# Graph layer with mixture of experts: a deeper node program, its weights loaded in the edge stage, and neighbour lists stored in four groups

### What does this kernel compute?

```python
xn = layernorm(x)
def coo_sum(rows, cols, a, b):                 # 206250 edges
    return zeros.at[rows].add(relu(a[rows] + b[cols]))
m1 = coo_sum(src, dst, xn @ W1_1 + b1_1, xn @ W2_1 + b2_1)
m2 = coo_sum(dst, src, xn @ W1_2 + b1_2, xn @ W2_2 + b2_2)
gnn = relu(xn @ Wr + br + concat([m1, m2]) @ Wo + bo)
x = x + gnn + linear_attention(xn)             # 4 heads, k and v normalised, kv = k^T v / S
h = layernorm(x)                               # gate: logits = h @ gate_w + gate_b, top 1 of 8
x = x + nan_to_num(expert_ffn(h, top1(softmax(logits)), capacity=977) * prob)
```

### What does the change do?

The projection stores the neighbour lists as four groups of 13, 12, 12 and 12 blocks from SyncE's queue, each 8 steps after its VectorE work began; VectorE does two blocks a step from steps 18, 25, 32 and 39. The buffers of the node stage's weights and biases are allocated for the whole kernel, and are loaded in the edge stage; `rank` and `ones` of the routing stage are filled at the start of the projection. In `nodes` the normalisation, the transpose behind it, the stores and the gate come one tile later. Buffers are shared to make room: `wq` and `wo` of the attention lie in the place of Wo, `kpart` in `sq`, a wide temporary in the bias rows, and four of the experts' scratch tiles in `x_sb`.

```diff
+        nw = NodeWeights()
+        nw.wo = sb(ctx, "wo", [128, 4, D])
+        nw.gw = sb(ctx, "gw", [128, 2, NE])
+        nw.rows = sb(ctx, "brows", [128, 4 * D])
...
@@ project
+    GROUP = (0, 13, 25, 37, NH)
+    START = (18, 25, 32, 39)
...
@@ project, block.sync
             for s in range(TT):
+                for g in range(4):
+                    if s == START[g] + 8:
+                        sp.wait_ge(s_nb, GROUP[g + 1])
+                        sp.dma_start(tabs.gather[GROUP[g] * 128:GROUP[g + 1] * 128, 2 * D:GW]
+                                     .rearrange("(h l) d -> l h d", l=128),
+                                     nbl[:, GROUP[g]:GROUP[g + 1], :, :].rearrange("p h r e -> p h (r e)").bitcast(F32)
+                                     ).then_inc(s_nbst, 16)
                 sp.wait_ge(s_gc, s + 1)
                 for r in SPLIT:
                     sp.dma_start(rows_g[r, s:s + 1, :], gs[r, s % 4:s % 4 + 1, :]).then_inc(s_stg[s % 4], 16)
+            sp.wait_ge(s_nbst, 16 * 4)
@@ project, block.scalar
-            act.wait_ge(s_nb, NH)
-            act.dma_start(tabs.gather[0:NH * 128, 2 * D:GW].rearrange("(h l) d -> l h d", l=128),
-                          nbl[:, :, :, :].rearrange("p h r e -> p h (r e)").bitcast(F32)).then_inc(s_zst, 16)
-            act.wait_ge(s_zst, 16 * 4)
+            act.wait_ge(s_zst, 16 * 3)
@@ project, block.vector
+            for e in range(NE):
+                V.memset(nw.rank[:, 0, e:e + 1], float(NE - e)).then_inc(s_tail, 1)
+                V.memset(nw.rank[:, 1, e:e + 1], float(e * CP)).then_inc(s_tail, 1)
+            V.memset(nw.ones[:, :], 1.0).then_inc(s_tail, 1)
...
-                if s == GATHER0 + NH // 2 + 1:
-                    dve.wait_ge(s_nbg, 16 * NH)
-                for _i in range(4):
-                    if s > GATHER0 + NH // 2 and h < NH:
-                        V.scalar_tensor_tensor(nbl[:, h, :, :], nbg[:, h, :, 1, :], node[:, h:h + 1],
-                                               nbg[:, h, :, 0, :], ALU.is_equal, ALU.mult).then_inc(s_nb, 1)
-                        h += 1
+                for g in range(4):
+                    size = GROUP[g + 1] - GROUP[g]
+                    if s == START[g]:
+                        dve.wait_ge(s_nbg[g], 16 * size)
+                    for h in range(GROUP[g] + 2 * (s - START[g]), min(GROUP[g] + 2 * (s - START[g]) + 2, GROUP[g + 1])):
+                        if s >= START[g]:
+                            V.scalar_tensor_tensor(nbl[:, h, :, :], nbg[:, h, :, 1, :], node[:, h:h + 1],
+                                                   nbg[:, h, :, 0, :], ALU.is_equal, ALU.mult).then_inc(s_nb, 1)
@@ edges, block.sync
             sp.wait_ge(s_flag, 11)
+            sp.dma_start(nw.gw[:, :, :], a["L0_ffn_gate_w"].rearrange("(k p) n -> p k n", p=128)).then_inc(nw.s_w, 16)
+            for dst, name, n in ((nw.bh[:, 0, :], "L0_gnn_bo", D), (nw.bh[:, 1, :], "L0_gnn_br", D),
+                                 (nw.bm, "L0_mix_bo", D), (nw.bg[:, :], "L0_ffn_gate_b", NE)):
+                sp.dma_start(dst, a[name].unsqueeze(0).to_broadcast([128, n])).then_inc(nw.s_w, 16)
...
+            sp.wait_ge(s_fold, 2)
+            sp.dma_start(nw.wo[:, :, :], a["L0_gnn_Wo"].rearrange("(k p) n -> p k n", p=128)).then_inc(nw.s_w, 16)
@@ nodes, block.sync
-            sp.dma_start(wo[:, :, :], a["L0_gnn_Wo"].rearrange("(k p) n -> p k n", p=128)).then_inc(s_w, 16)
-            sp.dma_start(gw[:, :, :], a["L0_ffn_gate_w"].rearrange("(k p) n -> p k n", p=128)).then_inc(s_w, 16)
-            for dst, name, n in ((bh[:, 0, :], "L0_gnn_bo", D), (bh[:, 1, :], "L0_gnn_br", D),
-                                 (bm[:, :], "L0_mix_bo", D), (bg[:, :], "L0_ffn_gate_b", NE)):
-                sp.dma_start(dst, a[name].unsqueeze(0).to_broadcast([128, n])).then_inc(s_w, 16)
@@ nodes, block.vector
                 if live(s - 1):
-                    link = residual(s - 1, 1 - b, (c - 1) % 4)
-                    normalise(s - 1, 1 - b, (c - 1) % 4, link)
-                if live(s - 3):
-                    dve.wait_ge(s_gate, s - 2)
-                    nc.vector.tensor_tensor(logits[0:P, bass.ds(s - 3, 1), :], p_g[0:P, 1 - b:2 - b, 0:NE],
+                    residual(s - 1, 1 - b, (c - 1) % 4)
+                if live(s - 2):
+                    normalise(s - 2, b, (c - 2) % 4)
+                if live(s - 4):
+                    dve.wait_ge(s_gate, s - 3)
+                    nc.vector.tensor_tensor(logits[0:P, bass.ds(s - 4, 1), :], p_g[0:P, b:b + 1, 0:NE],
                                             bg[0:P, :].unsqueeze(1), ALU.add).then_inc(s_lg, 1)
-            pipeline(dve, step, TT, 1, TT + 2, 3, 4)
+            pipeline(dve, step, TT, 1, TT + 3, 4, 4)
@@ nodes, block.scalar (the copy of p_xT and the four stores; the square root stays at s - 1)
-                t = s - 1
+                t = s - 2
@@ nodes, block.tensor (the transpose of the normalised tile, then the gate)
-                t = s - 1
+                t = s - 2
...
-                t = s - 2
+                t = s - 3
@@ route, block.vector
-            for e in range(NE):
-                link(V.memset(rank[:, 0, e:e + 1], float(NE - e)))
-                link(V.memset(rank[:, 1, e:e + 1], float(e * CP)))
-            link(V.memset(ones[:, :], 1.0))
```

More of the change, by code:

```diff
@@ L79, in graph_moe_kernel @@
         keep = sb(ctx, "keep", [128, TT, D])
+        nw = NodeWeights()
+        nw.wo = sb(ctx, "wo", [128, 4, D])
+        nw.gw = sb(ctx, "gw", [128, 2, NE])
+        nw.rows = sb(ctx, "brows", [128, 4 * D])
+        nw.bh = nw.rows[:, 0:2 * D].rearrange("p (k d) -> p k d", k=2)
+        nw.bm = nw.rows[:, 2 * D:3 * D]
+        nw.bg = sb(ctx, "bg", [128, NE])
+        nw.rank = sb(ctx, "rank", [128, 2, NE])
+        nw.ones = sb(ctx, "ones", [128, 128])
+        nw.s_w = sem("n_w")
         with ExitStack() as scope:
@@ L96, in graph_moe_kernel @@
             ix.ww = sb(scope, "ww", [128, 2, 2 * D])
-            project(nc, a, sem, sb, ps, tabs, ident, upper, pcol_i, pcol, x_sb, keep, ix)
-            edges(nc, a, sem, sb, ps, tabs, msum, ident, x_sb, keep, ix)
+            project(nc, a, sem, sb, ps, tabs, ident, upper, pcol_i, pcol, x_sb, keep, nw, ix)
+            edges(nc, a, sem, sb, ps, tabs, msum, ident, x_sb, keep, nw, ix)
             general(nc, sem, sb, ps, tabs, msum, ident, upper, pcol, keep, ix)
@@ L107, in graph_moe_kernel @@
         ex = Expert(a, sem, sb, ctx)
-        nodes(nc, a, ex, sem, sb, ps, tabs, msum, ntab, ident, x_sb, logits, out)
-        route(nc, sem, sb, ps, upper, x_sb, keep, logits, slots)
-        experts(nc, ex, sem, sb, ps, ntab, ident, keep, slots, out)
+        nodes(nc, nw, a, ex, sem, sb, ps, tabs, msum, ntab, ident, x_sb, logits, out)
+        route(nc, nw, sem, sb, ps, upper, x_sb, keep, logits, slots)
+        experts(nc, ex, sem, sb, ps, ntab, ident, x_sb, keep, slots, out)
 def turned(keep):
@@ L122 @@
 class Index:
+    pass
+class NodeWeights:
     pass
@@ L146, in chain_at, with project @@
     return link
-def project(nc, a, sem, sb, ps, tabs, ident, upper, pcol_i, pcol, x_sb, keep, ix):
+def project(nc, a, sem, sb, ps, tabs, ident, upper, pcol_i, pcol, x_sb, keep, nw, ix):
     full = E // 128
@@ L225, in project @@
         s_rowd = sem("e_rowd")
-        s_nbg = sem("e_nbg")
+        s_nbg = [sem(f"e_nbg{g}") for g in range(4)]
         s_nb = sem("e_nb")
         s_zst = sem("a_zst")
+        s_nbst = sem("e_nbst")
         s_stats = sem("a_stats")
@@ L299, in _, with group @@
             pool.tensor_copy(rawf[:, :, 0, :], raw[:, :, 0, :]).then_inc(s_rawf, 1)
+            def group(h):
+                return sum(h >= first for first in GROUP[1:4])
             def neighbours(h):
                 pool.indirect_dma_start(nbg[:, h, :, :, :].rearrange("p r k e -> p (r k e)"), None, tabs.halves,
-                                        bass.IndirectOffsetOnAxis(hidx[:, h:h + 1], 0)).then_inc(s_nbg, 16)
+                                        bass.IndirectOffsetOnAxis(hidx[:, h:h + 1], 0)).then_inc(s_nbg[group(h)], 16)
             pool.wait_ge(s_prep, 4)
@@ L521, in _, with edges @@
                     last.then_inc(s_T, 1)
-def edges(nc, a, sem, sb, ps, tabs, msum, ident, x_sb, keep, ix):
+def edges(nc, a, sem, sb, ps, tabs, msum, ident, x_sb, keep, nw, ix):
     BALANCE = float(E - 2 * PADS * CAP)
@@ L583, in edges @@
         key = sb(st, "key_f", [128, FLAT], U16)
-        same = sb(st, "same", [128, NT], BF16)
+        same = sb(st, "same", [128, CUT], BF16)
+        wide = nw.rows[:, :].bitcast(BF16)
         equal = sb(st, "equal", [128, NS, NB], BF16)
@@ L603, in edges @@
         lnv = sb(st, "lnv", [128, 2])
-        wq = sb(st, "wq", [128, 2, D])
-        wo = sb(st, "woT", [128, 2, D])
+        wq, wo = nw.wo[:, 0:2, :], nw.wo[:, 2:4, :]
         xc = sb(st, "edge_xc", [128, 2, P])
@@ L611, in edges @@
         kacc = sb(st, "kacc", [128, 2, 2, HD + 1])
-        kpart = sb(st, "kpart", [128, 2, 2, HD])
```

(57 more changed lines are left out.)

### What does the profiler show before the change?

How to read it: one execution, slowest core, us unless ns; L and a number is a source line. 1 busy time by engine, 2 the same in 40 slices (tenths; PEclk the granted TensorE clock), 3 DMA queues, 4 the chain that set the end, 5 groups by cost and what they waited for, 6 DMA issues and landing times. The chain is left out here.

```text
span 2998.0 us, 50565 instructions
## 1 busy us (share of the span) xinstructions
PE 2535.0 (85%) x12526; PEld 1010.1 (34%) x12526; DVE 2016.0 (67%) x4007; ACT 1336.9 (45%) x2127; POOL 1800.6 (60%) x1921
## 2 busy tenths in 40 slices
PE   4868988888888888888888888888876865999997
PEld 2322222222222222222222222222215653676675
DVE  6778888888887777788788887767654553222222
ACT  1225555555555555455555555555432321333333
POOL 2537777777777777677777777777753322223222
PEclk8989999999999999898889888899878987999999
DMA  8468888888888888788888888888857642124320
GB/s 204 142 202 257 254 251 257 255 253 255 252 249 255 255 257 255 239 264 258 262 264 262 257 263 264 261 259 264 264 183 238 205 144 56 58 70 118 75 58 1
DMA packets 268922, 632.83 MB, mean 211 GB/s; under 512 B 70293, under 2 KB 126102, under 8 KB 268853
## 3 DMA queue, kind: packets, MB, share of 16 engines
q0 software_dynamic: 139360, 500.09, 55.1%
q1 hardware_dynamic: 95481, 107.53, 11.3%
q10 hardware_dynamic: 34012, 24.39, 2.8%
HBM read 559.65 MB, written 78.18 MB: 213 GB/s over the span
## 5 line engine op out<-in xcount | busy, mean ns | idle before, releaser
L746 POOL DMA_INDIRECT gb<-gtab,gidx x1616 | 1533.6, 949 | 556.5 <-issue 457.8
L992 ACT ACTIVATE gb<-gb 128x1024 f32<-128x1024 f32 x808 | 851.0, 1056 | 785.2 <-DVE gb L821 749.0
L821 DVE TENSOR_TENSOR gb<-gb,p_bc 128x1024 f32<-128x1024 f32 x808 | 949.3, 1216 | 269.5 <-DMA gb<-gtab,gidx 130.7
L1077 PE MATMUL p_bc<-win,hotT 32*128 32x512 f32 x3232 | 763.3, 662 | 122.0 <-DVE gb L821 119.3
L1101 PE MATMUL p_win<-gb,edge_hot 128*32 128x512 f32 x3232 | 467.8, 650 | 2.2 <-ACT gb L992 2.2
L1077 PEld LDWEIGHTS p_bc<-win,hotT 32*128 32x128 f32 x3232 | 211.3, 187 | 629.5 <-DVE gb L821 528.3
L1088 PE MATMUL p_win<-ww,own 128*32 128x512 f32 x1616 | 232.1, 698 | 65.9 <-ACT wres L1002 52.0
L830 DVE SCALAR_TENSOR_TENSOR equal<-gb,p_op 128x512 bf16<-128x512 int16 x404 | 274.4, 679 | 0.0
L1808 POOL DMA_INDIRECT out<-y,slot_out x64 | 65.9, 1030 | 344.0 <-DVE y L1895 327.8
L1938 PE MATMUL p_y<-w,hT 128*128 128x256 f32 x1024 | 222.4, 380 | 0.7 <-ACT hT L1826 0.7
L1926 PE MATMUL p_hid<-tokT,w 128*128 128x512 f32 (+1 forms) x512 | 212.7, 576 | 0.9 <-DVE tokT L1864 0.9
(11 more groups left out here) (266 smaller groups left out, 2215.5 us busy)
## 6 DMA issues: line engine op xcount, KB each, us to landing
gb<-gtab,gidx POOLq DMA_INDIRECT x1616
msum<-wres SPq DMA_DIRECT2D x388, 64.0 KB
w<-in_L_ffn_w SPq DMA_DIRECT2D x16, 1024.0 KB, 7.1
rows<-relrows SPq DMA_DIRECT2D x404, 32.0 KB
gtab<-gs SPq DMA_DIRECT2D x50, 224.0 KB
nparts<-msum SPq DMA_DIRECT2D x50, 224.0 KB
ntab<-xr ACTq DMA_DIRECT2D x50, 224.0 KB
hktab<-hkst SPq DMA_DIRECT2D x50, 112.0 KB
```

Of the source, the lines that this page charges most:

```text
L746: pool.indirect_dma_start(gb[:, c, s, :], None, tabs.gather, bass.IndirectOffsetOnAxis(gidx[:, b, s, c:c + 1], 0)).then_inc(s_g[c], 16)
L821: V.tensor_tensor(gb[:, c, u, 0:2 * D], gb[:, c, u, 0:2 * D], p_bc[:, u, :], ALU.add).then_inc(s_add, 1)
L992: S.activation(gb[:, c, u, 0:2 * D], gb[:, c, u, 0:2 * D], ACT.Relu).then_inc(s_relu, 1)
L1077: last = T.matmul(p_bc[:, u, :], hotT[strip, b, c * 128:(c + 1) * 128], win[strip, b, :], start=True, stop=True)
```

### What were the times without the change?

| | before |
|---|---|
| median of 3 runs | 2999.74 us (2999.26 to 3008.63) |
| profiled execution, its time and its span | 2999.8 us, 2998.0 us |
| busy share PE, DVE, ACT, POOL | 85%, 67%, 45%, 60% |
| projection | 0 to 184 us |
| one step of its loop on VectorE, before the neighbour lists begin, and with four of them | 1.93 us, 2.71 us |
| four list operations (L472) | 1.13 us |
| edge stage | 184 to 2252 us; GpSimd issues a gather every 1.25 us |
| node stage | 2252 to 2461 us; one tile every 3.79 us (first `hb` at 2268.39, last at 2454.09) |
| of one node tile on PE: `p_h` twice 4 passes, `p_mT`, `p_xT`, `p_g` | 1.97, 0.59, 0.43, 0.50 us, partly overlapped |
| routing stage | first memset at 2461.52, first reduction at 2463.74 us |

### Faster or slower?

The kernel now needs 1.6% less time.

The changed kernel takes 2951.89 us (median of 4 runs, 2945.05 to 2955.07) against 2999.50 us before: ratio 0.9835, 95% interval 0.9812 to 0.9859, about 48 us faster. The profiled execution took 2955.07 us, its span is 2953.3 us. The page after has the same work (PE 2536.2 us busy against 2535.0, POOL 1800.8 against 1800.6); what changed is waiting.

What follows compares the result with a forecast made beforehand. Bounds: projection's gather wait and single store, SyncE's six transfers before the node stage, node-loop waits of VectorE and TensorE. 2999.7 - 17 - 4.3 - 24 - 2.2 + 2 = 2954 us, 8 times in 10 between 2942 and 2970.

Steps and rivals of the forecast that it cites:

- the node loop: Node stage: the next tile's residual fills VectorE's 0.93 us and TensorE's 0.75 us waits; 3.3 us a tile, 24 us gained.
- the projection: Projection loop: the 12.68 us wait for the last neighbour gather goes and steps get cheaper; ends 17 us earlier.
- the early node weights: Start of the node stage: six weight and bias transfers leave SyncE's queue ahead of the first tile; 4.3 us gained.
- the tail: Projection's end: the whole store's wait goes, but the last group's store precedes the last three rows; nothing beyond 17 us.
- The routing stage: Routing stage: it loses its 17 memsets, 2.2 us gained.
- The edge stage: Edge stage: paced by GpSimd's gathers, it loses 0 to 4 us to the extra loads, taken as 2.
- The feared slower case: Edge stage: new transfers shift SyncE's row loads and message stores, 0.14 us per window, 57 us back, near 3011 us; slower 0.02.

### Why the prediction held, and which of its terms did not

The change made the kernel 48 us faster (2999.50 to 2951.89 us, ratio 0.9835), where 2954 us had been forecast. The main cause is the node loop: with its normalisation, transpose, stores and gate put back to their old tile, and all else changed, the kernel took 2981.94 us (ratio 0.9942), and the stretch from first to last residual add of the node stage grew from 163.6 to 190.9 us. The second is the projection: put back alone, it gave 2971.39 us (ratio 0.9904) and moved the first edge gather from 167.0 to 186.3 us. The total was right, but one step failed in its mechanism and other sizes were off in ways that cancelled, which is luck. For the loop and the early node weights together 28.3 us had been forecast; from the last edge gather to the stage's last residual add the trace shows 229.3 us before and 201.7 us after, 27.6 us less, and all of it is the loop's: with the old loop and the early weights it was 229.3 us again.

**The node loop: the mechanism right, the size too small.** Forecast: VectorE no longer stands for the square root (0.93 us a tile) nor TensorE for the normalised tile (0.75 us; over the 38 waits of that row it is 0.73); 3.3 us a tile, 24 us in all. Both waits are gone from the trace. The steady tile went from 3.78 to 3.12 us, close to the bound that TensorE's own work (about 3.0 us) and ScalarE's (about 3.1 us) had set; adding a margin to it was the miss. Of TensorE's waits in the steady part the longest in total is its weight load's for ScalarE's copy of the transposed sums (6.3 us over 29 waits). Against the kernel that had the old loop and everything else new, the loop is worth 27.3 us. That the traced mean of 3.34 us a tile looks like the forecast 3.3 is chance: it is 3.12 us and two long tiles, of 5.98 and 11.13 us.

**The early node weights: the failed step.** Forecast: six transfers leave SyncE's queue ahead of the first tile, so 4.3 us go. The queue time did go, and the first residual add came 5.5 us sooner after the last edge gather (38.1 against 43.6 us). But SyncE issues the first two experts' weights, 4 MB, behind the loads of the fifth and the sixth tile, so the later tile loads wait behind them while the transfer engines are full, at some 340 GB/s. The issuing itself stood too: SyncE spent 5.82 us on the bias row behind the second expert's weights, so the seventh tile's load was issued only at 2259.38 us. Before the sixth tile's residual add VectorE stood 3.71 us for stores that landed late, and before the seventh's TensorE stood 8.26 us for the load: the eighth residual add was 71.0 us after the last gather against 71.7 us before. Over all kernels with the experts' loads in that place it was 67.9 to 71.1 us in four with the early node weights, and 70.0 and 71.7 us in two without, so on average 1 us of the start's 5 was left. How much of the stall is the full engines and how much the late issue was not separated; with the experts' loads moved to the stage's end both are gone. With the node weights loaded in the node stage again the kernel took 2950.75 us (ratio 0.9800), no slower, and the stage's last residual add came 200.6 us after the last gather against 201.7. Only with the experts' loads moved to the stage's end did the early weights count: 192.8 us against 197.9 us, in one trace of each. I had added up queue time and not asked what the sooner tiles would run into. The Trainium skill, page DMA: Bandwidth & Descriptors, section Queues, rings and completion order, says that on each transfer engine descriptors are consumed in ring order; the trace agrees, with TensorE released after 8.26 us by a tile load that had been issued after the experts' weights.

**The projection: the stall right, the tail missed.** Forecast: 12.7 us of wait and 4 us of cheaper steps, 17 us for the loop, and nothing for the store. The loop got 15.9 us shorter (117.6 to 101.7 us from the first to the last projected tile); the steps with two lists took 2.18 us in most cases where 2.15 had been worked out. It began 1.9 us later (59.20 against 57.30 us), and the cause of that is open. But before, the single store of all lists, 12.2 us from issue to landing, had held the next stage 9.22 us after the last tile; with four stores of 4.2 to 4.6 us it is 3.57 us. With the groups kept and one store at the end the next stage began at 169.30 us instead of 164.50, so the split store is worth 4.8 us. I named that wait and then counted it as nothing, for fear of the last group's store in the queue; it was issued at 156.85 us, 4 us ahead of the last tile, and did not hold it.

**The routing stage.** Forecast 2.2 us for its 17 memsets; from the last residual add to the first expert's copy it is 1.7 us less. The deeper loop's drain, one tile more, lies in the same span. With the old loop put back and the memsets still early the span is 64.6 us against 66.9 us before: 2.3 us for the memsets, close to the forecast. Six kernels with the deeper loop have 65.2 to 65.7 us there, so the drain gives 0.6 to 1.1 us back.

**The edge stage: more than allowed, and the reason is open.** Forecast 0 to 4 us for the extra loads, taken as 2. The trace has 5.9 us more between first and last gather (2044.1 against 2038.2). That it is the extra loads is not shown: of five kernels that had them two took 2038.4 and 2038.5 us, no more than before, and the others 2040.5, 2042.1 and 2044.1 us. The two that loaded in the node stage again took 2048.0 and 2047.6 us, but on another chip, where the kernel before took 3009.28 us and not 3001.24 us, so they do not clear the loads either. GpSimd's gathers, 1616 of them at 1.25 us, pace the stage in all. The cause of the differences between these kernels was not found. The feared slower case, 0.14 us more in each of 404 windows, did not come.

### What carries over to other kernels?

A wait inside a software pipeline is best priced by the steady step of the engine that becomes the limit (3.12 us here against a bound of about 3.1), while a transfer taken out of a queue is worth its queue time only if the next full queue does not take it back: look for the next large load behind it. Small loads made early and large prefetches made late belong together; alone the first gave nothing that could be seen and the second 2.7 us, which is within the spread of like kernels; the pair gave 7.8 us (200.6 to 192.8 us). A large store that ends a stage is worth splitting where its parts are ready early: 4.8 us here.

### What did the runs show of the hardware?

With the first tiles' loads brought forward by 5 us, the eighth tile behind a 4 MB burst was worked on only 1 us sooner on average (67.9 to 71.1 us after the last gather in four kernels, 70.0 and 71.7 us in two without); the 16 transfer engines were busy in nearly every slice of the burst (338 GB/s over 20 us). In the same burst one issue in SyncE's queue took 5.82 us (4.04 to 6.74 us in the other kernels with it), where the same issue for the first expert took 0.57 us, and stores in ScalarE's queue landed late enough to hold VectorE 3.71 us. The lists' store of 1568 KB took 11.6 to 12.2 us to land in three kernels; in quarters of 384 to 416 KB it took 4.2 to 4.6 us each, beside the tile stores of the same queue, without holding the loop: most steps with two lists took 2.18 us with these stores as with the single one.
